# C rows laid out by chunk, and a reordered heads stage, in a state-space plus attention layer pair

## The diff under test

In the scan: `xp_d` is laid out chunk by chunk, so that the two C rows of a unit are contiguous in DRAM and each tile is one replicated row of 1024 instead of two of 512; the casts of weights that GpSimd issues go to other units; the first six loads of `ew` are issued at unit 96 instead of 124, and SyncE's wait for all `wqkb` casts moves from unit 124 to the first load that reads them. In the tail: V tiles 8 to 15 of head 1 are no longer made there. In the heads stage: the V tiles run one block later (blocks 0 to 28 instead of 0 to 27); the rope sum goes from VectorE to GpSimd; the rope and norm matmuls go to `psL`, the bank of the softmax sums, four a pair's query block and one more in the step before the sums, at the steps of `PREP`; the wait for the V of a pair moves from the pair's start to the first use of it.

```diff
-    d_xpd = nc.dram_tensor("xp_d", [65, S], BF16, kind="Internal").ap()
+    d_xpd = nc.dram_tensor("xp_d", [4, 65, 512], BF16, kind="Internal").ap()
...
-    v_pos = lambda hd, st: hd * 12 + st if st < 12 else 24 + hd * 4 + st - 12
+    pv_at = lambda j, qc, st: 40 + 32 * j + 8 * qc + st
+    v_pos = lambda hd, st: hd * 12 + st if st < 12 else 20 + st - 12
+    def v_at(j, qc, s):
+        vt = 8 * (j * 4 + qc) + s + 24
+        return vt // 32, vt % 32
...
-        for st in range(12):
+        for st in range(8):
             v_tile0(1, st)
...
-            if p == 5 and 8 <= di < 16:
-                gp.dma_start(out=d_wqkb[2 * di - 16:2 * di - 14],
-                             in_=d_wqk[2 * di - 16:2 * di - 14]).then_inc(sem["wqc"], 16)
-            if p == 3 and di < 16:
-                dma(gp, "pc", d_wob[4 * di:4 * di + 4], d_wo[4 * di:4 * di + 4])
+            if (p == 5 and 8 <= di < 14) or (p == 1 and di in (8, 9)):
+                k = di - 6 if p == 5 else di - 8
+                gp.dma_start(out=d_wqkb[2 * k:2 * k + 2],
+                             in_=d_wqk[2 * k:2 * k + 2]).then_inc(sem["wqc"], 16)
+            if (p == 3 and di < 13) or (p == 7 and di in (8, 9, 10)):
+                k = di if p == 3 else di + 5
+                dma(gp, "pc", d_wob[4 * k:4 * k + 4], d_wo[4 * k:4 * k + 4])
...
         def cb_ld(tc, p):
             if tc >= 1:
                 sync.wait_ge(sem["shp"], tc * UPC - 8 + p + 1)
-            row = d_xpd[32 + 2 * p:33 + 2 * p, :]
-            sync.dma_start(out=cb_sb[:, p * 1024:(p + 1) * 1024].rearrange("p (n w) -> p n w", n=2),
-                           in_=bass.AP(row.tensor, row.offset + tc * TW, [[0, 128], [S, 2], [1, TW]])
+            sync.dma_start(out=cb_sb[:, p * 1024:(p + 1) * 1024],
+                           in_=repl_ap(d_xpd[tc, 32 + 2 * p:33 + 2 * p, :], 1024)
                            ).then_inc(sem[CBS[p]], 16)
...
             j = e % 79 if e < 237 else 79
+            if e == 64:
+                sync.wait_ge(sem["wqc"], 128)
...
-            if g == UPC - 4:
+            if g == 96:
                 sync.wait_ge(semn["woc"], 256)
                 for e in range(NEW):
                     e_ld(e)
-                sync.wait_ge(sem["wqc"], 128)
...
+    PREP = [(0, 4), (0, 5), (0, 6), (0, 7), (1, 0), (1, 4), (1, 5), (1, 6), (1, 7),
+            (2, 0), (2, 4), (2, 5), (2, 6), (2, 7), (3, 0), (3, 4)]
... (GpSimd: rq_make holds the two multiplies of before, made two tiles ahead)
+                if jj == 0:
+                    gp.wait_ge(sem["hpd"], pv_prep0(i, 0) + 1)
+                else:
+                    gp.wait_ge(sem["hpc"], 2 * (i - 8) + 1)
+                gp.wait_ge(sem["hgq"], i + 1)
+                gp.wait_ge(sem["hgs"], i + 1)
+                gp.tensor_tensor(prep_tile(jj, cc)[:, (cc % 4) * 512:(cc % 4 + 1) * 512],
+                                 rq_c[:, (i % 2) * 512:(i % 2 + 1) * 512], rq_s[:],
+                                 op=OP.add).then_inc(sem["hrp"], 1)
+                if i + 2 < 8 * NJ:
+                    rq_make(i + 2)
... (TensorE)
+        def prep(i, kind, b):
+            cc, n = cc_at(i), 2 * (i - 8) + kind
+            if b >= 1 and PREP[n % 16][1] == 4:
+                t.wait_ge(sem["hln"], b)
+            if n >= 1:
+                t.wait_ge(sem["hpc"], n)
+            if kind == 0:
+                last = t.matmul(psL[:], c_swap[:], prep_tile(i // 8, cc)[:, (cc % 4) * 512:(cc % 4 + 1) * 512],
+                                start=True, stop=True)
+            else:
+                t.wait_ge(sem["hgs"], i + 1)
+                last = t.matmul(psL[:], c_ones[:], rq_q[:, (i % 2) * 512:(i % 2 + 1) * 512],
+                                start=True, stop=True)
+            last.then_inc(sem["hpp"], 1)
... (attn_v)
+            t.wait_ge(sem["hvr"], 32 * (j + 1))
             t.wait_ge(sem["hex"], 16 * (b + 1))
...
+            if b < 28:
+                t.wait_ge(sem["hpc"], (b + 1) // 4 * 16 + (0, 5, 10, 15)[(b + 1) % 4])
... (before the loop; the loop)
-        for hd in range(2):
-            for st in range(12, 16):
-                v_tile0(hd, st)
+        for st in range(12, 16):
+            v_tile0(0, st)
...
             t.wait_ge(sem["hrp"], 8 * (j + 1))
-            t.wait_ge(sem["hvr"], 32 * (j + 1))
             for qc in range(4):
                 for s in range(8):
                     scores(j, qc, 2 * s)
                     scores(j, qc, 2 * s + 1)
-                    if j + 1 < NJ:
-                        v_tile(j + 1, qc, s)
-                        if qc < 2:
-                            prep((j + 1) * 8 + qc * 4 + s // 2, s % 2)
+                    if j * 4 + qc < 29:
+                        v_tile(j, qc, s, 0, 8)
+                    if j + 1 < NJ and (qc, s) in PREP:
+                        n = PREP.index((qc, s))
+                        prep((j + 1) * 8 + n // 2, n % 2, j * 4 + qc)
... (ScalarE and VectorE: the bound of the next pair)
-                    if qc == 2 and st == 5 and j + 1 < NJ:
+                    if qc == 3 and st == 6 and j + 1 < NJ:
                         bound(j + 1)
...
-                v.wait_ge(sem["hpd"], n + 1)
-                v.wait_ge(sem["hgs"], i + 1)
-                v.tensor_tensor(prep_tile(jj, cc)[:, (cc % 4) * 512:(cc % 4 + 1) * 512],
-                                rq_c[:, (i % 2) * 512:(i % 2 + 1) * 512], rq_s[:],
-                                op=OP.add).then_inc(sem["hrp"], 1)
```

More of the change, by code:

```diff
@@ L457, in _ @@
             sync.wait_ge(semn["eps"], C_E0 + n + 1)
-            dma(sync, "xps", d_xpd[:, n * 512:(n + 1) * 512],
+            dma(sync, "xps", d_xpd[n],
                 xp_sb[0:65, n * 512:(n + 1) * 512])
@@ L569, in _build, with head_done @@
     gb = lambda o: bass.AP(gm[:].tensor, gm[:].offset + o, [gm[:].ap[0], [1, 128], [0, 8]])
-    def pv_at(jj, qc, st, kind):
-        if qc < 2:
-            return 48 * jj + qc * 16 + 2 * st + kind
-        return 48 * jj + 32 + (qc - 2) * 8 + st
-    v_pos = lambda hd, st: hd * 12 + st if st < 12 else 24 + hd * 4 + st - 12
-    pv0_v = lambda hd, st: hd * 12 + st if st < 12 else 24 + hd * 4 + st
-    CC0 = (0, 1, 2, 4, 5, 6, 3, 7)
[L579 to L583, removed]
-    cc_at = lambda i: CC0[i % 8] if i < 8 else i % 8
-    head_done = lambda hd: 48 if hd < 2 else pv_at(hd // 2, 1 if hd % 2 == 0 else 3, 7, 0) + 1
+    pv_at = lambda j, qc, st: 40 + 32 * j + 8 * qc + st
+    v_pos = lambda hd, st: hd * 12 + st if st < 12 else 20 + st - 12
+    pv0_v = lambda hd, st: hd * 12 + st if st < 12 else 32 + st - 12
+    CC0 = (0, 1, 2, 4, 5, 6, 3, 7)
+    pv_prep0 = lambda i, kind: (20 if i < 6 else 24) + 2 * i + kind
+    cc_at = lambda i: CC0[i % 8] if i < 8 else i % 8
+    def v_at(j, qc, s):
+        vt = 8 * (j * 4 + qc) + s + 24
+        return vt // 32, vt % 32
+    def head_done(hd):
+        if hd == 0:
+            return pv0_v(0, 15) + 1
+        b = (16 * hd + 15 - 24) // 8
+        return pv_at(b // 4, b % 4, 7) + 1
     def wv_load(gp, hd):
@@ L1318, in _ @@
                 dma(gp, "woc", d_woutb[k], d_woutT[k])
-            if p == 5 and 8 <= di < 16:
-                gp.dma_start(out=d_wqkb[2 * di - 16:2 * di - 14],
-                             in_=d_wqk[2 * di - 16:2 * di - 14]).then_inc(sem["wqc"], 16)
-            if p == 3 and di < 16:
-                dma(gp, "pc", d_wob[4 * di:4 * di + 4], d_wo[4 * di:4 * di + 4])
[L1324 to L1327, removed]
+            if (p == 5 and 8 <= di < 14) or (p == 1 and di in (8, 9)):
[5 more added lines that the diff above has]
+                dma(gp, "pc", d_wob[4 * k:4 * k + 4], d_wo[4 * k:4 * k + 4])
+            if p in (1, 5) and 25 <= di < 29:
+                k = 2 * (di - 25) + p // 5
+                dma(gp, "pc", d_w1b[4 * k:4 * k + 4], d_w1[4 * k:4 * k + 4])
+            if p in (1, 5) and 41 <= di < 45:
+                k = 2 * (di - 41) + p // 5
+                dma(gp, "pc", d_w2b[4 * k:4 * k + 4], d_w2[4 * k:4 * k + 4])
         gp.wait_ge(sem["sbx"], NU)
@@ L1341, in dtr_ld @@
                 sync.wait_ge(sem["sdt0"], tc * DC)
-            sync.dma_start(out=dtr[:], in_=repl_ap(d_xpd[64:65, :], TW, off_elems=tc * TW)
+            sync.dma_start(out=dtr[:], in_=repl_ap(d_xpd[tc, 64:65, :], TW)
                            ).then_inc(sem["dtl"], 16)
@@ L1500, in _build @@
                                  [xc_a[:].ap[0], [0, 8], [1, 512]])
+    newsem("hpp", "hpc")
     newsem("hsc", "hex", "hav", "hls", "hlc", "hlb", "hrl", "ho", "hrp", "hgq", "hgs", "hdv",
            "htn", "hln", "hln2", "hnb", "wgo", "wg0", "wg1")
+    PREP = [(0, 4), (0, 5), (0, 6), (0, 7), (1, 0), (1, 4), (1, 5), (1, 6), (1, 7),
+            (2, 0), (2, 4), (2, 5), (2, 6), (2, 7), (3, 0), (3, 4)]
     psS, psV, psO, psL = bank(0, 2048), bank(4, 1024), bank(6), bank(7)
@@ L1510, in _, with rq_make @@
         gp.wait_ge(sem["srs1"], 128)
+        def rq_make(i):
+            cc = cc_at(i)
```

(98 more changed lines are left out.)

## What the kernel has to compute

```python
def _L0_attn_ref(x, ...):                      # state-space layer, D_INNER 2048, D_STATE 16
    x_ssm, z = jnp.split(x @ in_proj_w.T, 2, axis=-1)
    xc = _silu(causal depthwise conv of width 4 over x_ssm)
    xp = xc @ x_proj_w.T                       # dt_r (1), Bv (16), Cv (16) of each token
    dt = softplus(dt_r @ dt_proj_w.T + dt_proj_b)
    dA, dBx = exp(dt * A), dt * Bv * xc
    h = dA_t * h + dBx_t;  y = sum_n h * C_t   # scan over 2048 tokens
    return (y + xc * D) * silu(z) @ out_proj_w.T
x = x + layernorm(_L0_attn_ref(layernorm(x), ...))

def _moe_attn(x, ...):                         # 16 heads of 64, 8 experts, top 2
    q, k = rope(x Wq), rope(x Wk)
    v = einsum('bsd,bhse,hedp->bhsp', x, gate_v, Wv)
    att = softmax(q k^T / 8);  o = att v
    return einsum('bhsp,bhse,hepd->bsd', o, gate_o, Wo)
src = ln(src + _moe_attn(src));  src = ln(src + relu(src @ W1 + b1) @ W2 + b2)
x = x + layernorm(src)
```

## The kernel as it stood

| what | us |
|---|---|
| time, median of 3 executions (lowest to highest) | 3785.48 (3700.12 to 3914.07) |
| the profiled execution's own time | 3704.64 |
| its span, slowest core | 3703.1 |
| busy: TensorE / VectorE / ScalarE / GpSimd | 2990.0 / 2265.1 / 1946.6 / 1457.1 |
| idle of GpSimd before the C multiply, until a C tile landed | 41.7, 10 times |
| idle of VectorE before the scan, until GpSimd's C multiply | 40.1, 36 times |
| chain that ended last, by engine: TensorE / VectorE / DMA / GpSimd | 33% / 16% / 12% / 8% |

### Profiler output for the unedited kernel

The page is one execution under the profiler, slowest core; times in us unless marked ns, Lnnn a source line. Parts: engine busy times, 40 slices in busy tenths (PEclk is TensorE's granted clock), DMA queues, the critical chain, the costliest instruction groups (busy, mean ns, idle before and its releaser), DMA issues.

```text
span 3703.1 us, 56294 instructions; the slowest of 8 cores (3663.9 to 3703.1 us)
## 1 busy us (share of the span) xinstructions
PE 2990.0 (81%) x18368; PEld 1396.8 (38%) x18368; DVE 2265.1 (61%) x1961; ACT 1946.6 (53%) x2979; POOL 1457.1 (39%) x1121
## 2 busy tenths in 40 slices
PE   3846775777677677778899999999698898999998
PEld 2323443444344344433233333333243343444443
DVE  3969997999899899955755555554113223312233
ACT  5447786898789788831466666666700000022211
POOL 0119997999799889910311112110000000000111
PEclk8978677999899899988999999999798999999999
DMA  4426566445644742251111012001387787843430
GB/s 111 68 37 107 90 95 134 140 120 97 151 140 97 119 151 95 69 137 41 28 20 24 13 23 46 13 12 40 58 138 149 110 134 157 196 128 125 131 106 37
DMA packets 176560, 341.67 MB, mean 92 GB/s; under 512 B 14068, under 2 KB 76280, under 8 KB 174360
## 3 DMA queue, kind: packets, MB, share of 16 engines
q1 hardware_dynamic: 148008, 248.02, 28.6%
q0 software_dynamic: 28272, 90.06, 13.9%
HBM read 384.16 MB, written 67.90 MB: 122 GB/s over the span
## 4 chain that ended last, share of the span: by engine, by line
PE 33%; issue 16%; DVE 16%; DMA 12%; ACT 9%; POOL 8%; SPq 3%; DVEq 0%; POOLq 0%; ACTq 0%
DMA g_ring<-go_d 8%; PE ps L1538 8%; POOL hc L1313 7%; PE ps L2008 6%; DVE hb L983 6%; PE ps L1984 5%; PE ps L1585 3%; ACT da L1207 3%; ACT att L1663 3%; DVE caccB L415 2%; DVE vgt L1683 2%; PE ps L1571 2%; PE ps L1595 2%; PE ps L1963 1%; DMA ew<-woutb 1%
## 5 line engine op out<-in xcount | busy, mean ns | idle before, releaser
L983 DVE TENSOR_TENSOR_SCAN hb<-da,tk,ps 128x1024 f16<-128x1024 f32 x512 | 1164.6, 2330 | 81.0 <-POOL hc L1313 40.1
L1313 POOL TENSOR_TENSOR hc<-hb,cb_sb 128x1024 f16<-128x1024 f16 x512 | 1087.3, 2128 | 84.2 <-DMA cb_sb<-xp_d 41.7
L1207 ACT ACTIVATE da<-dtD,c_A 128x511 f32<-128x511 f32 x1024 | 678.3, 712 | 159.1 <-DVE hb L983 157.3
L1663 ACT ACTIVATE att<-ps,nbias 128x1024 bf16<-128x1024 f32 x512 | 538.0, 1110 | 306.0 <-PE ps L1571 305.5
L654 PE MATMUL ps<-diag,uT 128*128 128x128 bf16 x4096 | 357.2, 237 | 156.3 <-DVE hb L983 153.7
L675 PE MATMUL ps<-hc,c_id 128*128 128x512 f16 x1024 | 347.7, 425 | 154.3 <-POOL hc L1313 153.7
L1538 PE MATMUL ps<-wv_sb,act_a 128*128 128x512 bf16 x1792 | 426.9, 381 | 38.9 <-DVE vgt L1683 36.9
L654 PEld LDWEIGHTS ps<-diag,uT 128*128 128x128 bf16 x4096 | 293.6, 107 | 368.9 <-issue 336.4
L2075 DVE TENSOR_TENSOR o<-xc_a,g_ring 128x4096 bf16<-128x4096 bf16 x30 | 68.7, 2292 | 363.6 <-DMA g_ring<-go_d 335.9
L1683 DVE TENSOR_TENSOR vgt<-ps,gv_tm 128x512 bf16<-128x512 f32 x224 | 154.7, 691 | 202.4 <-PE ps L1538 197.0
L1538 PEld LDWEIGHTS ps<-wv_sb,act_a 128*128 128x128 bf16 x1792 | 158.4, 97 | 280.5 <-issue 122.5
(11 more groups left out here) (223 smaller groups left out, 4166.2 us busy)
## 6 DMA issues: line engine op xcount, KB each, us to landing
ew<-woutb SPq DMA_DIRECT2D x192, 256.0 KB, 4.5
g_ring<-go_d SPq DMA_DIRECT2D x64, 512.0 KB, 24.7
wo_ring<-wob SPq DMA_DIRECT2D x16, 2048.0 KB, 28.5
w_ring<-w1b SPq DMA_DIRECT2D x64, 512.0 KB, 3.9
wz<-wzb SPq DMA_DIRECT2D x64, 256.0 KB, 3.9
wob<-wo POOLq DMA_DIRECT2D x16, 1024.0 KB, 12.0
wv_sb<-wv POOLq DMA_DIRECT2D x16, 1024.0 KB, 9.9
ew<-wqkb SPq DMA_DIRECT2D x46, 256.0 KB, 4.0
```

The lines of the kernel that those rows point to most:

```text
L983: v.tensor_tensor_scan(hb[:, (g % NHB) * 1024:(g % NHB + 1) * 1024], da[:, (g % NDA) * 1024:(g % NDA + 1) * 1024], psx(g), zcol[:, 0:1], o ...
L1207: last = s.activation(da[:, o + 1:o + 512], dtD[:, (di % 2) * TW + 1:(di % 2) * TW + 512], AF.Exp, scale=c_A[:, n:n + 1])
L1313: gp.tensor_tensor(hc[:, (g % NHC) * 1024:(g % NHC + 1) * 1024], hb[:, (g % NHB) * 1024:(g % NHB + 1) * 1024], cb_sb[:, p * 1024:(p + 1) * ...
L1663: s.activation(att[:, (n % RING) * 1024:(n % RING + 1) * 1024], psS[:, (n % 2) * 1024:(n % 2 + 1) * 1024], AF.Exp, bias=nbias[:, j:j + 1], ...
```

## A guess before measuring

VectorE's scan was taken to set the pace up to 1590 us, then TensorE in the heads; 22 us (turns) + 11 (tail) + 23 (heads) = 56 off 3704.64 gave 3649 us, range 3615 to 3695.

## On the chip

Faster: a run takes 2.6% less time than it did.

The changed kernel took 3606.01 us in the median of 4 runs (3601.04 to 3835.8), the kernel before 3744.51 us (3700.12 to 3914.07, 4 runs). The ratio is 0.9737, 95% interval 0.9708 to 0.9765: 2.6% faster. Some executions of either kernel had a lower granted clock on one die and took some per cent longer; the ratio leaves them out, which is why the medians lie further apart than it says. The two profiled executions took 3704.64 and 3608.27 us.

A forecast was written before the change was run, and what follows sets the result against it.

The forecast's parts named there:

- the turns: Scan, three changes to a new chunk of tokens: VectorE gets back 22 us, 14 at the first and 4 at each other.
- The second term: Scan turns: smaller waits shrink as each C tile is one row; 4 us back at each of the two later turns.
- GpSimd's waits for C tiles: Scan: of the 41.7 us that GpSimd waits for C tiles, VectorE gets 22 us back.
- The first term: Scan, first turn: SyncE's wait for the weight casts goes; VectorE gets 14 us back there.
- even spreading: Heads: rope work spread evenly over a pair's four blocks saves 3.7 us a pair, times 7 is 26 us.
- Forecast net 11 us: Tail before the heads: about 15 us go with eight V tiles, 4 come back from slower rope tiles.
- the V tiles: Tail before the heads: eight V tiles leave, four of them from the profiled row, so about 15 us go.
- GpSimd's slower rope sum: Before the heads: first rope tiles get slower, three GpSimd operations of about 1.1 us each; 4 us back.
- The block that now carries V beside the exponentials: Heads: this block goes from 23.01 us to about 26, giving 3 us back.
- The way to a slower kernel: Heads: rope matmuls, sums and readers queue for one PSUM bank, 3 us in each of 28 blocks; near 3725 us.

## Afterwards

### Why the forecast had the direction and missed the size

The forecast was 56 us off the profiled 3704.64, 3649 us, range 3615 to 3695, with 0.76 on a change within 2% and 0.2 on faster by more. The profiled executions differ by 96.4 us, and the ratio is 0.9737: the direction was right, the gain 1.7 times the forecast, the time 9 us below the range. The 96.4 us are 36.9 in the scan, 14.9 between scan and heads, 34.2 less 2.5 in the heads stage and 12.9 in the last stage.

- **Main cause, first half: the pitch of the C rows in DRAM.** At each of the three turns from one chunk of tokens to the next, the scan waits for newly loaded tiles of C rows. The forecast gave the turns 22 us: 14 for SyncE's wait for the weight casts, which goes, and 8 for the loads, as each tile becomes one row instead of two. The second term failed, in size and reason. With the contiguous layout alone, wait and casts left as they were, the scan ended 47.2 us earlier; with two separate pieces of 1,024 B a tile in rows 1,040 B apart the kernel kept that gain (3659 to 3668 us, 0.9877 of before), and with the old layout and only the pitch changed from 4,096 to 5,120 B it took 3656.3 us. The C loads then land in 7 to 8 us instead of 15 (medians). So the pitch was the cost, not the number or size of the pieces. The trace of the kernel before had two signs of it: SyncE took 1.6 us for the issue of a C load in the median (8.98 us for six at the first turn), and at the second and third turn, where no wait for casts stands, GpSimd waited 8.2 and 10.0 us for its first C tile all the same. The forecast also took GpSimd's waits for C tiles, 41.7 us, as all that could come back; VectorE stood idle 63 us in the same three stretches, and 60 of them went: 26 at the first turn, 17 at each of the others, where the forecast had 14 and 4. The first term was nearly right: with the contiguous layout and the casts at their old units, moving SyncE's wait (and its early loads of `ew`) was worth 10.8 us of the scan.
- **A step that the forecast lacked: the moved casts cost.** The casts of the weights, pulled together in the units before the first turn, held back a load of z weights and stopped TensorE for 21.8 us and the scan for 22.2. With the casts put back in the changed kernel the stall was gone and the scan ended 21.1 us earlier; idle time at the first turn rose from 0.6 to 4.8 us. So the scan's net was 37 us and not 60. In the time of the whole kernel it doesn't show: with the casts at their old units it took 3600.1 and 3600.5 us, against 3601 to 3608, since the last stage took longer there.
- **Main cause, second half: a bank of its own for the rope matmuls.** The forecast took 3.7 us off a pair of heads (four blocks), 26 in all, and explained it by even spreading. It was 5.3 us a pair and 34.2 over 27 blocks, and the spreading was not the reason: the same steps in the old shared banks gave 113.6 us a pair and a ratio of 0.9999. Two V tiles with a rope tile between them fall on the same one of two alternating banks of PSUM (the memory that TensorE writes), so TensorE waited for VectorE's gate before the next one (34.0 us in 27 blocks, none after; 37.7 with the spreading alone). The changed kernel without V a block later kept 107.6 us a pair, and with the rope sum back on VectorE 108.0. The wait for the pair's V sums at its start (13.5 us) went too; the run without V a block later still had that wait moved to the first use. So bank and moved wait together are shown by exclusion (with VectorE's order around the rope tiles, which moved with them); no run has one without the other, and their shares are read from these two waits alone. 10.6 us of the two came back as a longer wait for ScalarE's exponentials.
- **Between scan and heads: right mechanism, nearly right size.** Forecast net 11 us, measured 14.9. Taking V a block later back cost 11.7 of that (15 were forecast for the V tiles); GpSimd's slower rope sum cost 5.9 (4 forecast). The rest isn't isolated; kernels without any change there took 227 to 231 us for this stretch, and the 14.9 are counted from 230.8.
- **The block that now carries V beside the exponentials** was forecast 3 us longer and went from 23.01 to 24.28 us on the two profiled cores. Core 7 of the kernel before was the exception: on its other seven cores the same block took 24.3 to 24.6 us without V. In the changed kernel with V at its old time it took 23.4, so V costs about 0.9 there. The +2.5 us of the four blocks from 27 to 31 is the same exception: 93.9 to 94.4 us on the other seven cores before, 93.8 after.
- **The last stage** was 12.9 us shorter in the profile of the changed kernel, with its work unchanged. The eight cores of the one profile before took 1004 to 1028 us from block 31, those of the changed kernel 1003 to 1015, and the other kernels of this study up to 1034. That part of the 96 us isn't shown to come from the change, and no run here settles what moves it.
- **The way to a slower kernel** that the forecast named, queues at the bank of the sums, is not seen: the rope matmuls waited 0.4 us for it in 27 blocks. Its time of 3725 us doesn't follow from the forecast's own terms either: 12 us less at the turns and 28 blocks at 3 us more put 3649 at 3745.

### What to carry to other kernels

When small loads from DRAM land late, look at the addresses before the sizes: here rows 4,096 B apart, read together, cost twice the time to landing, and an unused kilobyte per row ended it. In a pair of alternating PSUM banks, an odd tile between two regular ones turns double buffering into single; give the odd ones another bank; spreading them didn't help here. Background loads moved away from one deadline can land on another: look at which loads are in flight where they go.

### What the runs showed of the hardware

- C loads of 256 KB, each two rows of 1,024 B sent to 128 partitions, landed in 15.3 us (median) with rows 4,096 B apart, in 7.7 with 1,040 B and in 7.1 with 5,120 B, with the same count of packets (176,560). One row of 2,048 B landed in 6.9. The Trainium skill, DMA: Bandwidth & Descriptors, Latency and other measured facts, tells of a loss of rate for copies with row pitches of 2 MiB and more and calls its mechanism an inference; here a loss shows at 4,096 B, and none of the runs shows the mechanism either. By the Trainium skill, same section, a padding of 192 B didn't cure its case of 4 MiB; here a pitch of 1,040 B, 16 B above 1,024, was free of the loss, and one of 4,096 plus a few bytes wasn't tried. The Trainium skill, DMA: Bandwidth & Descriptors, Specifications, puts the smallest piece for full rate at 512 B; that pieces of 1,024 B landed nearly as soon as those of 2,048 (7.1 and 7.7 us against 6.9) agrees with it.
- The slow loads held up others: SyncE took 36.69 us to issue the 16 loads of `ew` behind the second turn in the kernel before, 19.44 in the changed one and 18.96 with the contiguous layout alone.
- The rope sum of 128 x 512 (f32 in, bf16 out) took 1263 ns on GpSimd, where VectorE had taken 691 (medians).
